# Decoder layer: the order of VectorE's norm chain and Pool's products in cross-attention, and an earlier expert bias

### What does this kernel compute?

```python
x = layernorm(x + self_attention(x))            # rmsnorm and rope on q and k, softmax over 1024 keys
x = layernorm(x + cross_attention(x, ctx_1024)) # softmax over 64 context rows
x = layernorm(x + expert_ffn(x))                # each expert takes its best token of every group of 32
# in the last: result = relu(permuted @ W1 + b1) @ W2 + b2, sent back by the same permutation
```

### Which lines change?

The expert bias is loaded at the head of group 11 and made by Pool ahead of the residual rows, which come after it. In cross-attention the normalised probabilities get four buffers for two. The programs of PE, ScalarE and Pool are put in another order, the second residual on VectorE stands ahead of the statistics, and VectorE's norm chain waits for Pool's four products of the round; Pool's bias additions wait for the factors of that chain.

```diff
@@ -294,6 +294,10 @@
             load_shift(0)
 
             for i in range(GROUPS):
+                if i == PAIRS - AHEAD:
+                    sp.wait_ge(qn_ready, PAIRS)
+                    for dst, src in ((b2, io["b2"]), (b2_mask[:], io["b2_mask"]), (b2_ones[:], io["b2_ones"])):
+                        sp.dma_start(dst, src).then_inc(bias_loaded, 16)
                 if i == EARLY_GROUP:
                     load_early()
                 if i > 0:
@@ -312,10 +316,6 @@
                 store_attn(2 * i)
                 if i + 1 < GROUPS:
                     load_shift(i + 1)
-                if i == PAIRS - AHEAD + 1:
-                    sp.wait_ge(qn_ready, PAIRS)
-                    for dst, src in ((b2, io["b2"]), (b2_mask[:], io["b2_mask"]), (b2_ones[:], io["b2_ones"])):
-                        sp.dma_start(dst, src).then_inc(bias_loaded, 16)
             store_attn(2 * GROUPS - 1)
             for half in range(2):
                 sp.wait_ge(attn_written[half], 16 * GROUPS)
@@ -934,11 +934,6 @@
                 ins.then_inc(bias_step, 1)
                 pool.wait_ge(bias_step, steps[0])
 
-            pool.wait_ge(residual_rows, 16 * 2)
-            pool.wait_ge(proj_rows, 16 * 2)
-            for k in range(2):
-                nc.gpsimd.tensor_tensor(xb[k], xb[k], kept["b_proj"][:, None, :].to_broadcast([P, CHUNK, C]),
-                                        ALU.add).then_inc(residual_ready, 1)
             pool.wait_ge(rotated, PAIRS)
             pool.wait_ge(bias_loaded, 16 * 3)
             nc.gpsimd.tensor_copy(ones[:].rearrange("p (i g) -> p i g", g=GALL),
@@ -948,6 +943,11 @@
                 step(nc.gpsimd.tensor_scalar(b2_less, b2p[:], b2_mask[:, n:n + 1], None, ALU.mult))
                 step(nc.gpsimd.tensor_tensor(b2, b2, b2_less, ALU.subtract))
             step(nc.gpsimd.tensor_copy(b2p[:], b2))
+            pool.wait_ge(residual_rows, 16 * 2)
+            pool.wait_ge(proj_rows, 16 * 2)
+            for k in range(2):
+                nc.gpsimd.tensor_tensor(xb[k], xb[k], kept["b_proj"][:, None, :].to_broadcast([P, CHUNK, C]),
+                                        ALU.add).then_inc(residual_ready, 1)
 
 
 CHUNK = 4
@@ -1024,7 +1024,7 @@
         pT = sb("pT", [P, PAIRH, CW])
         total, total_act = sb("total", [P, 2, H]), sb("total_act", [P, H])
         rden = sb("rden2", [P, CHUNK, H])
-        pn = sb("pn", [P, 2, H * KC])
+        pn = sb("pn", [P, CHUNK, H * KC])
         oT = sb("oT2", [P, 2, CW])
         y2 = sb("y2", [P, CHUNK, C])
         stats = sb("stats", [P, 2, CHUNK, 6])
@@ -1057,6 +1057,7 @@
         def p_count(k, t):
             return k * CHUNK + t + 1
 
+        PROB_BANK = (0, 1, 0, 1)
         BANK_USE = ((("P2", -1), ("aT", 2), ("x1T", 1), ("O", -1), ("P0", 0)),
                     (("P3", -1), ("V", -1), ("proj", 2), ("q", 1), ("P1", 0)))
         FIRST = {"aT": A0, "proj": A0, "x1T": B0, "q": B0}
@@ -1141,7 +1142,7 @@
             def turn_probs(k, t):
                 pe.wait_ge(normalised, p_count(k, t))
                 for h in range(PAIRH):
-                    mm = pe.transpose(W[t % 2][:, h * P:(h + 1) * P], pn[:, t % 2, h * P:(h + 1) * P], ident[:])
+                    mm = pe.transpose(W[PROB_BANK[t]][:, h * P:(h + 1) * P], pn[:, t, h * P:(h + 1) * P], ident[:])
                 mm.then_inc(full["pT"], 1)
 
             def turn_rows(k):
@@ -1183,19 +1184,18 @@
                 if before:
                     bank_free(pe, 0, 0, c)
                     turn_probs(c - 1, 2)
-                if now:
-                    scores(c, 1)
-                if before:
                     bank_free(pe, 1, 0, c)
                     turn_probs(c - 1, 3)
                 if now:
-                    scores(c, 2)
+                    scores(c, 1)
                 if c + 2 < CHUNKS:
                     bank_free(pe, 0, 1, c)
                     turn_rows(c + 2)
                 if before:
                     bank_free(pe, 1, 1, c)
                     values(c - 1)
+                if now:
+                    scores(c, 2)
                 if c + 1 < CHUNKS:
                     bank_free(pe, 0, 2, c)
                     turn_normed(c + 1)
@@ -1235,7 +1235,7 @@
             def probs_out(k, t):
                 act.wait_ge(full["pT"], p_count(k, t))
                 wait(act, full["V"], k)
-                nc.scalar.copy(pT[:, :, t * P:(t + 1) * P], W[t % 2][:].rearrange("p (h q) -> p h q", q=P)) \
+                nc.scalar.copy(pT[:, :, t * P:(t + 1) * P], W[PROB_BANK[t]][:].rearrange("p (h q) -> p h q", q=P)) \
                     .then_inc(taken["pT"], 1)
 
             def rows_out(k):
@@ -1279,17 +1279,11 @@
                     ins = scaled(1, t, x_all[:, k * CHUNK + t, :], y2)
                 ins.then_inc(x2_ready, 1)
 
+            rows_out(A0)
             for c in range(CHUNKS + 2):
                 now, before = c < CHUNKS, 1 <= c <= CHUNKS
-                if before:
-                    probs_out(c - 1, 2)
-                    probs_out(c - 1, 3)
                 if now:
                     expo(c, 0)
-                if c + 2 < CHUNKS:
-                    rows_out(c + 2)
-                if now:
-                    expo(c, 1)
                 if before:
                     values_out(c - 1)
                 if c >= 2:
@@ -1297,15 +1291,17 @@
                 if c + 1 < CHUNKS:
                     normed_out(c + 1)
                 if now:
-                    expo(c, 2)
-                    expo(c, 3)
+                    for t in range(1, CHUNK):
+                        expo(c, t)
                 if c + 1 < CHUNKS:
                     query_out(c + 1)
                 if now:
-                    probs_out(c, 0)
-                    probs_out(c, 1)
+                    for t in range(CHUNK):
+                        probs_out(c, t)
                 if c + 2 < CHUNKS:
                     first_norm(c + 2)
+                if c + 3 < CHUNKS:
+                    rows_out(c + 3)
 
         @block.vector
         def _(dve):
@@ -1390,15 +1386,16 @@
                     first_residual(c + 2)
                 if now:
                     sums(c, 2)
+                if before:
+                    second_residual(c - 1)
                 if ahead:
                     last = statistics(0, y1, taken["proj"], a_count(c + 2))
-                if before:
-                    second_residual(c - 1)
-                    last = statistics(1, y2, taken["O"], c)
                 if now:
                     sums(c, 3)
-                if ahead or before:
-                    norm(last, 0 if ahead else 1, 1 if before else 0)
+                if before:
+                    last = statistics(1, y2, taken["O"], c)
+                dve.wait_ge(normalised, min(c + 1, CHUNKS) * CHUNK)
+                norm(last, 0 if ahead else 1, 1 if before else 0)
 
         @block.gpsimd
         def _(pool):
@@ -1416,21 +1413,24 @@
 
             def normalise(c, t):
                 pool.wait_ge(rden_ready, p_count(c, t))
-                wait(pool, full["pT"], p_count(c, t) - 2)
-                nc.gpsimd.tensor_tensor(pn[:, t % 2, :].rearrange("p (h k) -> p h k", k=KC),
+                wait(pool, full["pT"], p_count(c - 1, t))
+                nc.gpsimd.tensor_tensor(pn[:, t, :].rearrange("p (h k) -> p h k", k=KC),
                                         pr[:, t, :].rearrange("p (h k) -> p h k", k=KC),
                                         rden[:, t, :, None].to_broadcast([P, H, KC]), ALU.mult) \
                     .then_inc(normalised, 1)
 
             output_bias(0)
+            output_bias(1)
             project_bias(A0)
             for c in range(CHUNKS):
-                if c + 1 < CHUNKS:
-                    output_bias(c + 1)
                 for t in range(CHUNK):
                     normalise(c, t)
+                pool.wait_ge(factors, c + 1)
+                if c + 2 < CHUNKS:
+                    output_bias(c + 2)
                 if c + 3 < CHUNKS:
                     project_bias(c + 3)
+
 
 
 ROUTE_SPLIT = 2
```

### What does the profiler show before the change?

One profiled execution on the slowest core, in us unless ns is written; L12 is line 12 of the kernel. 1 busy time (PEld: TensorE's weight loads), 2 busy tenths in 40 slices (PEclk: granted clock), 3 DMA queues, 4 the chain that ended last, 5 costly groups with the idle time before them and its releaser, 6 DMA issues. The chain is left out here.

```text
span 1067.3 us, 19332 instructions
## 1 busy us (share of the span) xinstructions
PE 893.7 (84%) x7708; PEld 414.0 (39%) x7708; DVE 594.1 (56%) x1151; ACT 740.9 (69%) x1109; POOL 232.6 (22%) x122
## 2 busy tenths in 40 slices
PE   5759999999999999989599968888888476579884
PEld 2422323233232332223133345555555344466652
DVE  7943335453344434412832378888988656526676
ACT  2347999899998989989399946666667544424434
POOL 4422211222112221002800044444433200010000
PEclk9788999999999999999799999898899879769996
DMA  3267123221122211254000031111300030000003
GB/s 116 72 104 169 45 53 80 70 58 43 41 70 70 62 43 37 71 158 136 1 11 11 10 104 40 40 40 50 135 1 1 0 159 3 2 4 2 2 2 158
DMA packets 92312, 60.70 MB, mean 57 GB/s; under 512 B 41009, under 2 KB 87985, under 8 KB 91825
## 3 DMA queue, kind: packets, MB, share of 16 engines
q1 hardware_dynamic: 92208, 59.28, 19.8%
HBM read 42.48 MB, written 16.78 MB: 56 GB/s over the span
## 5 line engine op out<-in xcount | busy, mean ns | idle before, releaser
L601 ACT ACTIVATE prob<-S 128x1024 f32<-128x1024 f32 x512 | 480.5, 1027 | 65.8 <-PE S L394 65.7
L408 PE MATMUL O<-prob,vall 128*32 128x512 f32 x2048 | 250.0, 607 | 0.0
L394 PE MATMUL S<-qst,kst 64*128 64x512 f16 x1024 | 169.7, 388 | 18.4 <-ACT prob L601 11.1
L394 PEld LDWEIGHTS S<-qst,kst 64*128 64x128 f16 x1024 | 35.4, 94 | 194.8 <-ACT prob L601 171.5
L408 PEld LDWEIGHTS O<-prob,vall 128*32 128x32 f32 x2048 | 54.0, 110 | 119.0 <-issue 111.4
L921 POOL TENSOR_TENSOR early<-early 128x1024 f32<-128x1024 f32 x11 | 21.9, 1989 | 281.3 <-DVE early L714 281.3
L1420 POOL TENSOR_TENSOR pn<-pr,rden 128x1024 f32<-128x1024 f32 x32 | 60.5, 1902 | 98.4 <-DVE rden L1345 53.6
L327 PE MATMUL X<-wqkv,early 128*128 128x256 f32 (+1 forms) x176 | 67.3, 516 | 9.5 <-DVE parts L683 9.5
L1136 PE MATMUL SS<-early 64*128 64x256 f32 x256 | 41.5, 449 | 28.5 <-DVE z L1331 25.3
L714 DVE COPY early<-X 128x512 f32<-128x512 f32 x22 | 15.2, 692 | 78.8 <-PE X L327 78.8
L728 DVE COPY oT<-O 128x512 f32<-128x512 f32 x32 | 22.0, 689 | 56.4 <-PE O L408 56.4
(11 more groups left out here) (187 smaller groups left out, 1449.9 us busy)
## 6 DMA issues: line engine op xcount, KB each, us to landing
qk_parts<-parts SPq DMA_DIRECT2D x64, 128.0 KB, 2.0
qst<-qk_parts SPq DMA_DIRECT2D x96, 64.0 KB, 2.4
kst<-qk_parts SPq DMA_DIRECT2D x96, 64.0 KB, 2.4
attn_scratch<-attn SPq DMA_DIRECT2D x32, 128.0 KB, 2.1
w<-in_W SPq DMA_DIRECT2D x1, 4096.0 KB, 12.5
w<-in_W2T SPq DMA_DIRECT2D x1, 4096.0 KB, 13.0
out<-x_all SPq DMA_DIRECT2D x8, 512.0 KB, 2.9
at<-attn_scratch SPq DMA_DIRECT2D x24, 128.0 KB, 2.8
```

What stands on the lines that cost most here:

```text
L394: mm = pe.matmul(S[tile % 3][:, parity * QW:(parity + 1) * QW], kst[rows, b % 2, pair, kt * P:(kt + 1) * P], qst[rows, b % 2, pair, qh * Q ...
L408: mm = pe.matmul(O[h * VW:(h + 1) * VW, :], vall[:, (b * KT + kt) % VSLOTS, g * HG + h, :], prob[:, n % PROBS, h, :], start=(kt == 0), sto ...
L601: nc.scalar.activation(prob[:, n % PROBS, 2 * j:2 * j + 2, :].rearrange("p h q -> p (h q)"), S[tile % 3][:], ACT.Exp, scale=1.0 / (D ** 0. ...
```

### How fast was the old version?

| | |
|---|---|
| time, median of 3 | 1058.84 us (1058.46 to 1061.18) |
| profiled execution | 1069.04 us, span 1067.3 us |
| PE busy | 893.7 us (84%) |
| ACT busy | 740.9 us (69%) |
| DVE busy | 594.1 us (56%) |
| POOL busy | 232.6 us (22%) |

### Did it help?

Faster: a run takes 5.0% less time than it did.

| | before | after |
|---|---|---|
| time, median of 4 | 1060.01 us (1058.46 to 1061.28) | 1006.5 us (1004.33 to 1009.96) |
| profiled execution, span | 1069.04 us, 1067.3 us | 1007.65 us, 1005.9 us |
| DVE busy | 594.1 us | 540.3 us |
| ACT busy | 740.9 us | 739.6 us |
| PE busy | 893.7 us | 871.3 us |

The ratio is 0.9504, with a 95% interval of 0.9478 to 0.953: 53.5 us less by the medians. The profiled execution of before lay 9 us over its median, and 8.5 us of the distance of the two spans lie behind cross-attention (212.55 us there against 204.00, and 200.7 to 208.1 in the profiles of the experiments), where nothing was changed; they are no part of the gain.

What follows compares the result with a forecast made beforehand. ScalarE's exponentials were taken to bound that self-attention phase and PE's 24.26 us to be the cross-attention round's floor. 13 us (bias) plus 32 us (eight rounds at 4 us) made 45 us off 1058.84: 1014 us, range 1000 to 1032.

Steps and rivals of the forecast that it cites:

- the bias: Self-attention, group 13: expert bias loaded a good group earlier gives back nearly all of ScalarE's 13.74 us pause, 13 us.
- the mechanism in cross-attention: Cross-attention: four buffers let the third product go early, leaving 1.9 us of product, then 3.5 us of chain; about 3 us less.
- the round: Cross-attention: a round of 28.99 us was to fall to about 25 us.
- the number of rounds: Cross-attention: eight rounds at 4 us each were to give 32 us.
- the floor: Cross-attention: PE, busy 24.26 us of the round, was taken as the limit below which a round can't go.
- the regrouped programs: Cross-attention: earlier scores and regrouped copies were to take a further 1 to 2 us out of VectorE's row per round.
- Half and half: Experiment theory, cross-attention: half the gain from removing the collision, half from regrouping; old programs with new buffers about 1028 us.

### Why was the prediction right, and where its sizes were off?

**The main cause.** The kernel lost time because VectorE's norm chain, 19 tiny dependent steps, ran beside Pool's wide operations on SBUF, and steps of it stood still until a Pool operation was done. With that removed in cross-attention alone (four buffers, the two waits and Pool's new order; the programs of PE, ScalarE and VectorE otherwise as before) the stage took 204.1 us instead of 235.45: 31.4 of its 38.2 us. A round shows how. VectorE was busy 25.71 us of 28.99 before and 20.44 us of 24.26 then, 5.3 us of held steps less; in return it waited 2.02 us for Pool's last product, and it waited 1.5 us less for PE's scores: 4.7 us. That Pool's late products kept PE itself waiting can't be the main cause: in the kernel before PE waited 1.3 us for them in the whole stage. Moving the expert bias out of the early norm chain's way took ScalarE's pause of 13.74 us away; with the bias put back alone the kernel took 1016.9 us for 1006.5. By these numbers the collisions are some 42 to 45 of the 53.5 us; by the medians they are more, as the kernel without any regrouping took 1009.19 us, 50.8 us less than before.

**Right: the bias.** The forecast was 13 us from a pause of 13.74 us. Put back, the pause was 13.28 us and the time 10.4 us longer.

**Right: the mechanism in cross-attention, and that buffers matter.** The forecast was that four buffers let the third product go early and leave the chain clean. With two buffers and all else as changed, the stage took 213.4 us instead of 197.3 and the kernel 1021.01 us. The regrouped programs with two buffers, Pool's old order and neither wait took 1030.48 us; four buffers added to that, and nothing else, gave 1008.31 us, 22.2 of the 24.0 us down to the changed kernel.

**Off: the round, and the number of rounds.** The forecast was 25 us a round and 32 us in the stage, eight rounds at 4 us; measured were 23.05 us in the middle of the stage and 38.2 us in all. Two terms were mis-sized, in opposite directions.

The first is the floor: PE's 24.26 us of busy time in a round of the kernel before were read as fixed work. They were the same work, partly at a lower clock. PE stood idle for 4.2 us at the turn of the round, until VectorE had ended its chain and made the first difference behind it, and the matmuls after that ran slowly. The windows of the kernel before show it (length, PE busy, granted clock, DMA share, GB/s):

```profile
704.40:708.60 4.20, 0.00 (x0) 0.97 0.00 0
708.60:712.20 3.60, 3.56 (x16) 0.56 0.02 5
```

After the change the clock stayed at 1.00 in such a round and PE was busy 22.57 us of 23.05. Scores that had come 1.76 us late for VectorE came 0.28 us late with the old programs and only the collision removed. So the collision cost twice, once on VectorE and once through PE's clock; the forecast's 3 us a round for it was 4.7 us. What the clock is worth can be read from the kernel with the regrouped programs alone, in two neighbouring rounds whose chains are equally long (8.7 and 8.8 us). Their first scores and the transposes behind them, from PE's timeline:

```profile
659.28 1.13 PE L1137 MATMUL SS<-early 64*128 64x256 f32 x8 [2.02 <-DVE z L1327]
660.35 1.09 PE L1115 MATMUL W<-ident,early 128*128 128x128 f32 x8
...
685.50 1.13 PE L1137 MATMUL SS<-early 64*128 64x256 f32 x8 [2.22 <-DVE z L1327]
686.57 1.97 PE L1115 MATMUL W<-ident,early 128*128 128x128 f32 x8
```

The first round keeps a clock of 1.00 and takes 26.2 us; in the second the clock is 0.64 from 685.5 to 690.2, and the round takes 27.3 us. So about 1.1 us of such a round go with the clock.

The second is the count of eight. From one end of the chain to the next, five rounds gained 5.1 to 7.5 us each, 31.5 us together, and the rest of the stage 6.7 us; Pool's projection bias, for one, runs in only five of the eight rounds. That 32 us came so near to 38.2 is partly luck: too little a round, and too many rounds.

**Right: the regrouped programs.** They were given 1 to 2 us a round. With the collision removed, a round took 24.26 us in the old order of the programs and 23.05 us regrouped: 1.2 us. Alone, with the collision left in, they gave a kernel of 1030.48 us, with 15.5 us less in the stage than before. Half and half, which I took from the two traces before the runs, was wrong: by the stage they add 6.8 us to a removed collision, by the medians 2.7 us.

**Not in the forecast: the waits.** The change places the chain by waits. Taking both away left 1006.09 us and rounds of 23.04 us. With four buffers the chain meets only the last 0.7 us of the fourth product, and Pool's next addition waits for ScalarE's norm in any case. With two buffers the waits and Pool's order together shortened the stage from 220.0 to 213.4 us.

The Trainium skill, "SBUF — State Buffer", section "SBUF: two separate sides", says that VectorE and GpSimd share one pair of SBUF ports, which is an exclusive lock held for a whole instruction, and names VectorE operations with two SBUF inputs or in a two-port mode as those that take part. The traces agree for the products and additions: with the regrouped programs alone, steps of 0.17 us took 1.91, 1.82 and 2.29 us beside Pool operations of 1.9, 1.9 and 2.36 us, while a maximum out of PSUM (1.22 us) and the statistics (1.34 us) took no longer beside Pool. Two of these three steps have one input, and no trace shows their mode. For one Pool operation of the expert bias the traces differ: it let two-input steps go 3.7 us after its start and ended after 5.4 us, so here it did not block them for the whole instruction; the rows are in the last section.

### What carries over to other kernels?

A chain of tiny dependent VectorE steps can pay most of each Pool operation that it meets, whatever its own work is; look in the timeline for steps that are ten times their neighbours and end with a Pool row. Move Pool's work to where VectorE reads PSUM, or let it finish earlier with more buffers; an added wait is worth testing by itself, since it may only stand where the stall stood. When PE idles behind such a stall, its busy time can hold a slow stretch too, so take PE's floor from rows at full clock. And before a gain is multiplied by the number of rounds, look at how many rounds really have the stall.

### What did the runs show of the hardware?

- TensorE's granted clock was 0.97 over an idle stretch of 4.2 us and 0.56 in the 3.6 us after it, close to the lower of its two levels (1.2 and 2.4 GHz). The eight score matmuls of a tile, from PE's timeline of the kernel before, took 2.08 us there and 1.14 us later in the same round. In the middle rounds of the changed kernel, where PE never waits for the difference at the turn of the round, the clock was 1.00. After the shorter gaps of 2.0 and 2.2 us shown above it stayed at 1.00 once and fell once.

```profile
708.64 2.08 PE L1136 MATMUL SS<-early 64*128 64x256 f32 x8 [4.25 <-DVE z L1331]
...
715.09 1.14 PE L1136 MATMUL SS<-early 64*128 64x256 f32 x8
```

  The Trainium skill, "TensorE: Matmul & The Clock Gate", section "Part 1: The HAM clock gate", has the clock follow how busy the engine has lately been; the windows with and without the gap of 4.2 us agree.
- Pool was not slowed by the collision: its product took 1.90 us beside VectorE's chain and away from it. All of the loss was VectorE's.
- Not every Pool operation held VectorE to its end. In the early norm chain of the kernel before, a step with two inputs (line 992, from 508.34) was let go 3.7 us after the start of Pool's `TENSOR_SCALAR` of 5.4 us, and three such steps behind it took 0.15 to 0.17 us while it went on; a step with one input (line 996) was then held until it ended. In the next `TENSOR_SCALAR` a two-input step (line 58) was let go after 3.7 us as well. From the timelines of Pool and VectorE:

```profile
507.52 5.45 POOL L948 TENSOR_SCALAR rb<-b2p,b_mask 128x2048 bf16<-128x2048 bf16 x1
...
508.34 2.91 DVE L992 TENSOR_TENSOR ms<-ms 128x4 f32<-128x4 f32 x1
511.17 0.15 DVE L993 TENSOR_TENSOR ms<-ms 128x4 f32<-128x4 f32 x1
...
511.52 1.47 DVE L996 TENSOR_SCALAR ms<-ms 128x4 f32<-128x4 f32 x1
```

- A chain that began 3.2 us later (two buffers) made a round 1.7 us longer, and one step held for 2.33 us (four buffers, Pool's old order, neither wait) made it 0.5 us longer. In the changed kernel, against which both are measured, PE is busy 98% of the round and VectorE waits for it: such a stall shows only in part. That PE's full row is the reason is argued and not tried by itself.
